# The routed feed-forward of layer 2 as one pipeline of 18 steps, and its gates split in three before they are turned

## The chip, the cores and the metric

The kernel runs on one core of a Trainium2 chip. The metric is the device time of one execution in microseconds (us), lower is better. A core has five engines that run side by side and wait for each other on semaphores: PE (TensorE: matrix products and turns into PSUM, with its weight loads, PEld), DVE (VectorE), ACT (ScalarE), POOL (GpSimd) and SP, which issues most of the transfers.

## What is computed

Four layers of gated cross-attention with a feed-forward each, on 2 batches of 512 tokens of 128 channels, in fp32. The change touches the two feed-forwards that have a router: that of layer 1 and, above all, that of layer 2. Cut to them, the reference is:

```python
# layer 1: every token weighs 16 experts; rw is [tokens, 16]
rw = _gating(hidden_states, sim_matrix, gates)
q = einsum('bte,bted->btd', rw, einsum('btc,ecd->bted', hidden_states, q_proj))   # k, v alike
...
# layer 2: 2 shared experts, and the best 4 of 16 routed ones
shared = einsum('tse,she->th', gelu(einsum('th,seh->tse', xt, shared_up)), shared_down)
probs = softmax(xt @ router_w.T)
gate = zeros_like(probs).at[..., topk_i].add(topk_p)          # 4 of 16 are not zero
act = gelu(einsum('th,reh->tre', xt, routed_up)) * gate[:, :, None]
routed = einsum('tre,rhe->th', act, routed_down)
x = x + tanh(g_ffn[2]) * (shared + routed)
```

Before it stands `x = x + tanh(g_xattn[2]) * attention(layernorm(x), ctx)`, after it the attention of layer 3.

## The kernel before, in words

The kernel is written engine by engine in plain order: for each engine a function per piece of work, and a block at the end (`scalar`, `vector`, `tensor`, `gpsimd`) that calls them in the order in which the engine runs them. Nothing is scheduled by a tool; each piece waits on semaphore counts. The parts follow each other: weights made ready, attention of layers 0 and 1 in 64 units, the routed feed-forward of layer 1 (`pe_f1_qkv` and what follows), the attention of layer 2 in 8 tiles of 128 tokens, its feed-forward (`pe_f2`, `act_f2`, `dve_f2`), and the attention and feed-forward of layer 3.

**Attention of layer 2.** For a tile t: scores (L531), largest value, exp, weighting (L568, L569), turn (`pe_turn`, L578 and L579), values (`pe_pv`, L598 and L599, ten instructions), then X is updated on DVE (`dve_xupd`, L617). The sum of `pe_pv` has one PSUM bank, so the next tile's `pe_pv` waits for `dve_xupd`. Behind it the tile is normalised again for the feed-forward: `dve_f_stats`, `pool_f_ln`, `dve_f_apply`, then `pe_y` turns it (L914) and `act_y` copies it into `YT` (L920).

**Gates.** There are four: numbers m = 0, 1 (layer 1, batch 0 and 1) and m = 2, 3 (layer 2). Each is: four products for the logits (`pe_logits`, L938, after the four tiles of its batch are in YT), a chain of small DVE operations with an exp on ACT in its middle (`dve_gate1a`, `dve_gate1b`, `dve_gate2a`, `dve_gate2b`), which leaves the weights RW as [128 tokens, 4, 16] in fp32. Then they are turned so that tokens lie along the row: `pe_rwT` (four fp32 turns, L948, 16 x 512), `act_rwT` copies that to `t3c` (L955), and t3c is split into three bf16 parts whose sum is the fp32 value, at partitions 0, 32 and 64 of T3. For m = 0, 1 and 3 POOL makes the parts (`pool_t3`, four operations on 16 x 512) and DVE copies them to T3 (`dve_t3_place`, L981 to L983); for m = 2 DVE makes them in place (`dve_t3`, six operations, L989 to L997). The table GATE says in which step of the surrounding loop each piece stands. `pe_select` (L1070) then spreads the weights of one pair of experts over the partitions with one bf16 product from T3.

**Feed-forward of layer 2.** For each batch b there are nine steps k: k = 0 is the pair of shared experts, k = 1 to 8 the eight pairs of routed ones. A step is an up product of 512 tokens (`up`, L1369, into bank 0 or 1), Gelu on ACT (L1412, into one of two buffers), for k > 0 the select and a multiplication on DVE (L1429), and a down product of four pieces (`down`, L1382) that adds into bank 5. On PE the loop issues up(k+1), select(k+1), down(k), so one up product stands ahead of the down products. In the source `pe_f2` is called once per batch: the ups of the second batch start when the first batch has issued its last down, and the first down of the second batch waits until DVE has emptied bank 5 (`dve_xupd_batch`, L1318).

At its start the call for batch 0 has the rest of the attention woven in (`rest2`): the turns of the tiles 5, 6 and 7 and gate 2. Gate 3 stands in its steps 0 to 7 (`gate(..., 2, 1, k)`). In steps 3 to 6 of batch 1, `first3` prepares the first tile of layer 3 (L660 and L690 on PE). ACT needs one table of functions for Exp and another for Gelu; a change loads a table.

Of the kernel before, what the change touches and what calls it, by code (L numbers as in the profile page):

```python
# [78 lines left out]
def build(nc, x, w128, w96, rows, mask, cf32, cbf, out):  # L79
# [64 lines left out]
    t3a = sb("t3a", [NE, SEQ])  # L144
    t3b = sb("t3b", [NE, SEQ], BF16)
# [23 lines left out]
    def row(name):  # L169
# [25 lines left out]
             "y_psum", "y_sb", "sq", "sqs", "rns", "lg_psum", "gate", "gate_act", "rw_ready", "rwt_psum", "t3_step", "t3_pool", "t3_ready",  # L195
# [577 lines left out]
    def nothing(eng, l, t):  # L773
        pass

    GATE = {1: (24, 26, 28), 2: (10, 11, 12)}

    GATE = {(1, 0): dict(norm=22, logits=24, a=(24, 25, 26), exp=26, b=(28,), turn=31, place=34),  # L780
            (1, 1): dict(norm=0, logits=4, a=(4, 5, 6), exp=7, b=(9,), turn=11, place=15),
            (2, 0): dict(norm=0, logits=11, a=(11,), exp=12, b=(12, 12), turn=13, place=13),
            (2, 1): dict(norm=0, logits=0, a=(0,), exp=1, b=(2, 3), turn=5, place=7)}

    def gate(eng, kind, l, b, i):

        if (l, b) not in GATE:
            return
        at = GATE[(l, b)]
        m = 2 * (l - 1) + b  # L790
        if i == at["norm"] and kind == "pool" and l == 1:
            pool_f1_norm(eng, b)
        if i == at["logits"] and kind == "pe":
            pe_logits(eng, l, b)
        if kind == "dve":
            for part, when in enumerate(at["a"]):
                if i == when and l == 1:
                    dve_gate1a(eng, b, part)
                elif i == when:
                    dve_gate2a(eng, b)  # L800
            for part, when in enumerate(at["b"]):
                if i == when and l == 1:
                    dve_gate1b(eng, b)
                elif i == when:
                    dve_gate2b(eng, b, part)
        if i == at["exp"] and kind == "act":
            (act_gate1 if l == 1 else act_gate2)(eng, b)
        if i == at["turn"]:
            if kind == "pe":
                pe_rwT(eng, m)  # L810
            if kind == "act":
                act_rwT(eng, m)
            if kind == "pool" and m != 2:
                pool_t3(eng, m)
        if i == at["place"] and kind == "dve":
            (dve_t3 if m == 2 else dve_t3_place)(eng, m)
# [126 lines left out]

    def pe_rwT(pe, m):
# [4 lines left out]
        mm.then_inc(S["rwt_psum"], 1)  # L949

    def act_rwT(act, m):
        act.wait_ge(S["rwt_psum"], m + 1)
        if m >= 1:
            act.wait_ge(S["t3_ready"], m)
        act.activation(t3c[:, :], bank[6][0:NE, :], ACT.Copy).then_inc(S["rwt_sb"], 1)  # L955

    t3c = sb("t3c", [NE, SEQ])
    T3_READ = [0, 0, 2 * NE + 8, 2 * NE + 16]

    t3h = sb("t3h", [NE, SEQ], BF16)  # L960
# [24 lines left out]
    def dve_t3(dve, m):

        dve.wait_ge(S["rwt_sb"], m + 1)
        dve.wait_ge(S["r_psum"], T3_READ[m])
        dve.tensor_copy(T3[0:NE, m % 2, :], t3c[:, :])  # L989
        dve.tensor_copy(t3b[:, :], t3c[:, :]).then_inc(S["t3_step"], 1)  # L990
        dve.wait_ge(S["t3_step"], 1)
        dve.tensor_tensor(t3a[:, :], t3c[:, :], t3b[:, :], ALU.subtract).then_inc(S["t3_step"], 1)
        dve.wait_ge(S["t3_step"], 2)
        dve.tensor_copy(T3[32:32 + NE, m % 2, :], t3a[:, :])
        dve.tensor_copy(t3b[:, :], t3a[:, :]).then_inc(S["t3_step"], 1)
        dve.wait_ge(S["t3_step"], 3)
        dve.tensor_tensor(T3[64:64 + NE, m % 2, :], t3a[:, :], t3b[:, :], ALU.subtract).then_inc(S["t3_ready"], 1)  # L997
# [47 lines left out]
    def dve_gate1b(dve, b):  # L1045
# [7 lines left out]
        dve.tensor_tensor(RW[b][:, :, :], wgt, col[2][:, :, :].to_broadcast([P, TPB, NE]), ALU.mult).then_inc(S["rw_ready"], 1)  # L1053
# [12 lines left out]
    def pe_select(pe, r, sel, t3):  # L1066
        pe.wait_ge(S["t3_ready"], t3)
# [263 lines left out]
    def dve_gate2b(dve, b, part):  # L1331
# [8 lines left out]
        if part == 1:  # L1340
# [8 lines left out]
            dve.tensor_tensor(RW[b][:, :, :], gt[2][:, :, :], gt[3][:, :, :], ALU.subtract).then_inc(S["rw_ready"], 1)  # L1349
# [8 lines left out]
    def rest2(eng, kind):  # L1358

        for i in (TILES + 5, TILES + 6):  # L1360
            ahead(eng, kind, 2, i)
            gate(eng, kind, 2, 0, i)

    def pe_f2(pe, b):
        def up(k):
            n = NUP * b + k
            if n >= 2:
                pe.wait_ge(S["gelu_ready"], n - 1)
            pe.matmul(bank[n % 2][:, :], w("up", 128, 128 * k), YT[:, b, 1:], start=True, stop=True).then_inc(S["up_psum"], 1)  # L1369

        def down(k):
            n = NUP * b + k
# [14 lines left out]
        if b == 0:  # L1387
            rest2(pe, "pe")
        for k in range(NUP):
            if k + 1 < NUP:  # L1390
                up(k + 1)
                if k == 0:
                    down(0)
                pe_select(pe, R2 + 8 * b + k, sel2[:, k, :], 2 + b + 1)
            if k:
                down(k)
            if b == 0:
                gate(pe, "pe", 2, 1, k)
# [473 lines left out]
```

## Time and profile before

| | |
|---|---|
| device time, median of 3 runs | 559.65 us (556.47 to 559.81) |
| the profiled execution: device time | 558.94 us |
| the profiled execution: span from first to last instruction | 557.1 us |
| so outside the span | 1.84 us |
| busy share: PE, DVE, ACT, POOL | 92%, 61%, 49%, 21% |
| mean granted clock of TensorE | 0.976 of 2.4 GHz |
| first up product of layer 2's feed-forward | at 408.50 us |
| first scores of layer 3 (behind its last down product) | at 457.95 us |

The profile is one execution; times in its views count from the start of the span. In the timeline a row is a start, a duration, engine, line, operation, output and inputs, and in brackets how long the engine was idle before and what ended that. PEld rows are weight loads, which run ahead of the products; a PE row's duration includes the latency to the result, so what PE gives to an instruction is read from the distance between starts, or from the chain of waits, which counts each moment once.

### The profile page before, as it was taken

The numbers are of one execution on the slowest core, as the hardware profiler recorded it, in microseconds if no ns is written. First come the engines' busy times: TensorE is split into PE (matmuls) and PEld (weight loads), VectorE is DVE, ScalarE is ACT, GpSimd is POOL, SyncE is SP. The second block draws the span as 40 slices with busy tenths as digits, with TensorE's granted clock in tenths as the row PEclk, the third lists the DMA queues.
The fourth block names the chain that finished last, engine by engine and source line by source line (L and its number), as shares of the span: only waits on it lengthen the run. The fifth ranks groups of instructions, "written<-read, shape, count | busy, mean of one in ns | idle before, by whom it ended". The sixth has DMA issues, their size and how long they took to land.

```text
span 557.1 us, 11246 instructions
## 1 busy us (share of the span) xinstructions
PE 514.0 (92%) x4002; PEld 353.2 (63%) x4002; DVE 341.7 (61%) x959; ACT 270.5 (49%) x954; POOL 118.4 (21%) x248
## 2 busy tenths in 40 slices
PE   7999899999999999997988889897979998999987
PEld 3555488888888888774323334676856554666663
DVE  1365578888998888876542333377963335566642
ACT  2556688787777778673010113206832332344431
POOL 1000112111214113112120002534210201244243
PEclk9999899999999999999998899999977999999998
DMA  8900400000000000000000000000000000000000
GB/s 245 323 2 2 151 2 2 1 1 2 2 1 2 0 2 2 0 4 0 0 1 1 0 1 1 0 1 2 1 0 2 1 1 0 4 1 3 10 14 21
DMA packets 5287, 11.23 MB, mean 20 GB/s; under 512 B 912, under 2 KB 3312, under 8 KB 4848
## 3 DMA queue, kind: packets, MB, share of 16 engines
q1 hardware_dynamic: 4416, 9.88, 5.4%
q10 hardware_dynamic: 816, 0.64, 0.4%
q8 instruction: 33, 0.54, 0.4%
q14 instruction: 22, 0.18, 0.1%
HBM read 9.99 MB, written 0.52 MB: 19 GB/s over the span
## 4 chain that ended last, share of the span: by engine, by line
PE 78%; DVE 11%; issue 5%; ACT 4%; DMA 1%; POOL 1%; SPq 0%; POOLq 0%; DVEq 0%; ACTq 0%
PE psum L531 12%; PE psum L598 10%; PE psum L578 5%; PE psum L1115 5%; PE psum L1458 4%; PE psum L1122 3%; PE psum L1382 3%; PE psum L1533 3%; PE psum L599 2%; PE psum L1369 2%; PE psum L1070 2%; PE psum L1297 2%; PE psum L274 2%; PE psum L295 2%; PE psum L309 2%
## 5 line engine op out<-in xcount | busy, mean ns | idle before, releaser
L556 ACT ACTIVATE E<-psum,nm 128x154 f32<-128x154 f32 x288 | 110.0, 395 | 49.2 <-DVE nm L546 25.1
L531 PE MATMUL psum<-G,xT 128*128 128x308 f32 x256 | 83.8, 435 | 1.0 <-ACT xT L674 0.7
L598 PE MATMUL psum<-VOM,PT 128*128 128x128 f32 x576 | 76.3, 275 | 0.5 <-DVE X L617 0.3
L598 PEld LDWEIGHTS psum<-VOM,PT 128*128 128x128 f32 x576 | 70.0, 192 | 0.9 <-DVE X L617 0.9
L556 ACT ACTIVATION_READ_ACCUMULATOR E<-psum,nm 128x1 f32 x288 | 60.5, 210 | 0.0
L568 DVE TENSOR_TENSOR NM<-E,rr 128x512 f32<-128x512 f32 x72 | 50.9, 707 | 2.5
L585 ACT ACTIVATE PT<-psum 128x640 f32<-128x640 f32 x72 | 50.5, 702 | 2.7 <-PE psum L579 2.7
L531 PEld LDWEIGHTS psum<-G,xT 128*128 128x128 f32 x256 | 42.5, 193 | 12.3 <-issue 6.8
L578 PE MATMUL psum<-cf_sb,NM 128*128 128x128 f32 x288 | 43.8, 274 | 4.7 <-DVE NR L569 2.7
L578 PEld LDWEIGHTS psum<-cf_sb,NM 128*128 128x128 f32 x288 | 33.9, 141 | 20.2 <-issue 8.9
L1115 PE MATMUL psum<-w_sb 128*128 128x512 f32 x64 | 36.0, 648 | 9.5 <-DVE w_sb L1138 9.5
L213 POOL TENSOR_SCALAR ve<-mv 128x1 f32<-128x1 f32 x40 | 7.8, 194 | 151.9 <-DVE mv L209 151.0
L541 DVE TENSOR_REDUCE nm<-psum 128x4 f32<-128x616 f32 x40 | 31.9, 797 | 13.1 <-PE psum L531 12.3
L1464 DVE TENSOR_REDUCE nm<-psum 128x4 f32<-128x616 f32 x32 | 25.3, 791 | 10.7 <-PE psum L1458 10.5
L541 DVE TENSOR_REDUCE nmr<-psum 128x4 f32<-128x616 f32 x32 | 25.5, 797 | 10.4 <-PE psum L533 9.7
L235 POOL TENSOR_SCALAR vef<-mvf 128x1 f32<-128x1 f32 x32 | 6.4, 201 | 109.5 <-DVE mvf L230 109.5
L1138 DVE TENSOR_TENSOR w_sb<-YT,psum 128x512 f32<-128x512 f32 x32 | 21.2, 683 | 12.1 <-PE psum L1070 12.0
L1458 PE MATMUL psum<-G,qT 64*128 64x308 f32 x128 | 25.2, 471 | 3.1 <-DVE nm L1464 1.7
L599 PE MATMUL psum<-VOR,PT 128*128 128x128 f32 x144 | 27.8, 275 | 0.0
L1382 PEld LDWEIGHTS psum<-w_sb 128*128 128x128 f32 x144 | 20.2, 208 | 11.3 <-DVE w_sb L1429 6.8
L1070 PE MATMUL psum<-T,cb_sb 96*128 96x512 bf16 x64 | 25.3, 401 | 1.1 <-DVE T L983 0.7
L1429 DVE TENSOR_TENSOR w_sb<-w_sb,psum 128x512 f32<-128x512 f32 x16 | 10.8, 687 | 23.4 <-ACT w_sb L1412 18.1
(265 smaller groups left out, 984.8 us busy)
## 6 DMA issues: line engine op xcount, KB each, us to landing
w_sb<-in_w SPq DMA_DIRECT2D x1, 2056.0 KB, 7.4
w_sb<-in_w SPq DMA_DIRECT2D x1, 1610.0 KB, 13.6
w_sb<-in_w SPq DMA_DIRECT2D x7, 192.0 KB, 7.1
w_sb<-in_w SPq DMA_DIRECT2D x4, 256.0 KB, 7.1
w_sb<-in_w SPq DMA_DIRECT2D x1, 1024.0 KB, 10.3
cb_sb<-in_cbf SPq DMA_DIRECT2D x1, 992.0 KB, 14.4
X<-in_x SPq DMA_DIRECT2D x1, 512.0 KB, 12.5
rows_sb<-in_rows ACTq DMA_DIRECT2D x1, 396.0 KB, 4.8
```

Of the source, the lines that this page charges most:

```text
L531: mm = pe.matmul(dst, lhs, G[l % 2][:, t // TPB, h:h + 2, :], start=True, stop=(l != 1))
L541: last = dve.tensor_reduce((nmr if l == 1 else nm)[:, u % 2, :].rearrange("p (i h) -> p i h", i=2), psum[:, 2 * (u % 2):2 * (u % 2) + 2, 0 ...
L556: a = act.activation(E[:, u % 2, j, 0:KEYS], sview(u)[j // 2][:, (j % 2) * KEYS:(j % 2 + 1) * KEYS], ACT.Exp, bias=nm[:, u % 2, j:j + 1], ...
L568: dve.tensor_tensor(NM[:, u % 2, :, :], E[:, u % 2, :, 0:P], r.to_broadcast([P, 4, P]), ALU.mult)
L578: pe.transpose(bank[4][:, j * P:(j + 1) * P], NM[:, u % 2, j, :], ident)
L585: act.activation(PT[:, u % 2, :, :], psum[:, 4:6, :].rearrange("p b q -> p (b q)")[:, 0:5 * P].rearrange("p (j q) -> p j q", j=5), ACT.Cop ...
L598: pe.matmul(o, PT[:, u % 2, j, :], VOM[l % 2][:, t // TPB, 4 * g + j, :], start=(g == 0 and j == 0), stop=False)
L599: pe.matmul(o, PT[:, u % 2, 4, :], VOR[l % 2][:, t // TPB, g, :], start=False, stop=(g == UNITS[l] - 1)).then_inc(S["pv"], 1)
L1070: pe.matmul(rbank(r)[:, :], sel, T3[:, (t3 - 1) % 2, :], start=True, stop=True).then_inc(S["r_psum"], 1)
L1115: pe.matmul(bank[4][:, :], w("qk", 128, 128 * e), weighted[r % 4], start=(e == 0), stop=(e == NE - 1))
L1382: mm = pe.matmul(bank[5][:, i * C:(i + 1) * C], src[:, i * P:(i + 1) * P], w("down", 128, 128 * k), start=(k == 0 and i == 0), stop=(k == ...
L1458: mm = pe.matmul(bank[i][:, 0:2 * KEYS], qT[r, t % 2, :], K3[t // TPB][r, 2 * g:2 * g + 2, :], start=True, stop=True)
```

## The change

It does three things.

1. **Split first, turn then (all four gates).** DVE splits RW into three bf16 parts while tokens still lie on the 128 partitions (`dve_split`: four operations on 128 x 64, into RW3, 96 columns of which 48 are used). PE turns the three parts in one go (four bf16 turns of 96 columns, L947), and ACT copies the result straight into T3 (L956). `pool_t3`, `dve_t3`, `dve_t3_place`, t3c and the entries `turn`/`place` on POOL and DVE go; `pe_select` waits for ACT's copy.
2. **Gate 2 sooner.** The last three rounds of layer 2's attention loop are written out by hand (`a2_tail`). The logits of gate 2 stand ahead of the values of tile 6; on DVE the whole gate and its split stand ahead of the normalisation of tiles 6 and 7. The Gelu table is loaded by a dummy operation on one column behind the copy of tile 4. The turns of tiles 5, 6 and 7 move into steps 0, 1 and 2 of the feed-forward (`f2_side`).
3. **One loop of 18 steps.** Steps n = 0 to 17 run over both batches. Up products have three banks (0, 1, 4) and three output buffers and stand two steps ahead. Batch 1 adds into bank 7, so it needn't wait for bank 5 to be emptied. Gate 3 stands at n = 4 (logits, exp), 6, 7 (rest, split) and 8 (turn).

Its core (what goes is in the functions shown above):

```diff
+    def dve_split(dve, m):
+        src, parts = RW[m % 2][:, :, :], [RW3[:, m % 2, :, 32 * i:32 * i + NE] for i in range(3)]
...
+        dve.tensor_copy(parts[0], src).then_inc(S["t3_step"], 1)
+        dve.wait_ge(S["t3_step"], 3 * m + 1)
+        dve.tensor_tensor(left[:, :, :], src, parts[0], ALU.subtract).then_inc(S["t3_step"], 1)
+        dve.wait_ge(S["t3_step"], 3 * m + 2)
+        dve.tensor_copy(parts[1], left[:, :, :]).then_inc(S["t3_step"], 1)
+        dve.wait_ge(S["t3_step"], 3 * m + 3)
+        dve.tensor_tensor(parts[2], left[:, :, :], parts[1], ALU.subtract).then_inc(S["rw_ready"], 1)
...
-            mm = pe.transpose(bank[6][0:NE, i * P:(i + 1) * P], RW[m % 2][:, i, :], ident)
+            mm = pe.transpose(rwT_psum[:, i * P:(i + 1) * P], RW3[:, m % 2, i, :], identb)
...
-        act.activation(t3c[:, :], bank[6][0:NE, :], ACT.Copy).then_inc(S["rwt_sb"], 1)
...
+        act.activation(T3[:, m % 2, :], rwT_psum, ACT.Copy).then_inc(S["rwt_sb"], 1)
...
-        pe.wait_ge(S["t3_ready"], t3)
+        pe.wait_ge(S["rwt_sb"], t3)
...
+    def a2_tail(eng, kind):
+        if kind == "pe":
+            pe_y(eng, 2, 3)
+            pe_turn(eng, 2, 7, 0)
+            pe_logits(eng, 2, 0)
+            pe_pv(eng, 2, 6, 0)
+            pe_y(eng, 2, 4)
+            pe_pv(eng, 2, 7, 0)
...
+    up_bank = [bank[0], bank[1], bank[4]]
+    up_out = [ge[:, 0, :], ge[:, 1, :], PCT[:, 0, :]]
+    down_bank = [bank[5], bank[7]]
...
+        up(0)
+        up(1)
+        pe_rwT(pe, 2)
+        for n in range(NF2):
+            if n + 2 < NF2:
+                up(n + 2)
+            b, k = divmod(n + 1, NUP)
+            if k and n + 1 < NF2:
+                pe_select(pe, r2(n + 1), sel2[:, k - 1, :], 3 + b)
+            down(n)
+            f2_side(pe, "pe", n)
```

How the rows move, at three places. First PE from the last turn of layer 2's attention to the first down product. Before (L598/L599 are values, L914 a turn of a tile, L938 logits, L948 the turn of the gate, L1369 up, L1382 down, L1070 select):

```order
L579 MATMUL psum<-cf_sb,NR 128x128
L598 MATMUL psum<-VOM,PT 128x128 x4
L599 MATMUL psum<-VOR,PT 128x128
L914 MATMUL psum<-cf_sb,xf 128x128
L598 MATMUL psum<-VOM,PT 128x128 x4
L599 MATMUL psum<-VOR,PT 128x128
L914 MATMUL psum<-cf_sb,xf 128x128
L938 MATMUL psum<-w_sb,YT 128x16 x4
L914 MATMUL psum<-cf_sb,xf 128x128
L1369 MATMUL psum<-YT,w_sb 128x512
L914 MATMUL psum<-cf_sb,xf 128x128
L948 MATMUL psum<-cf_sb,RW 16x128 x4
```

And the same place now (L921 logits, L897 a turn of a tile, L1395 up, L947 the turn of the gate, L1030 select, L1408 down):

```order
L579 MATMUL psum<-cf_sb,NR 128x128
L921 MATMUL psum<-w_sb,YT 128x16 x4
L598 MATMUL psum<-VOM,PT 128x128 x4
L599 MATMUL psum<-VOR,PT 128x128
L897 MATMUL psum<-cf_sb,xf 128x128
L598 MATMUL psum<-VOM,PT 128x128 x4
L599 MATMUL psum<-VOR,PT 128x128
L1395 MATMUL psum<-YT,w_sb 128x512 x2
L947 MATMUL psum<-cb_sb,RW 96x128 x4
L1395 MATMUL psum<-YT,w_sb 128x512
L1030 MATMUL psum<-T,cb_sb 128x512
L1408 MATMUL psum<-w_sb 128x128 x4
```

The logits moved ahead of the values of tiles 6 and 7, and two up products instead of one stand ahead of the gate's turn. Second, DVE behind gate 2's chain. Before, the split stands behind the turn:

```order
L1346 MATCH_REPLACE gt<-mr,gt 128x16 x4
L1349 TENSOR_TENSOR RW<-gt 128x64
L989 CAST T<-t3c 16x512
L990 CAST t3b<-t3c 16x512
L992 TENSOR_TENSOR t3a<-t3c,t3b 16x512
L994 CAST T<-t3a 16x512
L995 CAST t3b<-t3a 16x512
L997 TENSOR_TENSOR T<-t3a,t3b 16x512
L1429 TENSOR_TENSOR w_sb<-w_sb,psum 128x512
```

Now it stands ahead of it, and the normalisation of the last tiles follows (L228, L230, L247):

```order
L1306 MATCH_REPLACE gt<-mr,gt 128x16 x4
L1309 TENSOR_TENSOR RW<-gt 128x64
L933 CAST RW<-RW 128x4x16
L935 TENSOR_TENSOR left<-RW 128x64
L937 CAST RW<-left 128x4x16
L939 TENSOR_TENSOR RW<-left,RW 128x4x16
L228 BN_STATS st6f<-X 128x6
L230 BN_AGGR mvf<-st6f 128x2
L247 TENSOR_SCALAR xf<-X,mvf,rstdf 128x128
```

Six operations on 16 x 512 behind the turn became four on 128 x 64 ahead of it. Third, PE where the batches change. Before:

```order
L948 MATMUL psum<-cf_sb,RW 16x128 x4
L1369 MATMUL psum<-YT,w_sb 128x512
L1070 MATMUL psum<-T,cb_sb 128x512
L1382 MATMUL psum<-w_sb 128x128 x4
L1369 MATMUL psum<-YT,w_sb 128x512
L1070 MATMUL psum<-T,cb_sb 128x512
L1382 MATMUL psum<-w_sb 128x128 x8
L1369 MATMUL psum<-YT,w_sb 128x512 x2
```

Now gate 3 is turned behind the last down product of batch 0, with two ups of batch 1 already issued:

```order
L1395 MATMUL psum<-YT,w_sb 128x512
L1408 MATMUL psum<-w_sb 128x128 x4
L947 MATMUL psum<-cb_sb,RW 96x128 x4
L1395 MATMUL psum<-YT,w_sb 128x512
L1030 MATMUL psum<-T,cb_sb 128x512
L1408 MATMUL psum<-w_sb 128x128 x4
```

The two downs in a row and the two ups in a row are gone; the turn of the gate stands one step later.

## Rows read from the trace of the kernel before

**Rows 1.** The page: busy time and shares; granted TensorE clock in 40 slices.
```profile
PE 514.0 (92%) x4002; PEld 353.2 (63%) x4002; DVE 341.7 (61%) x959; ACT 270.5 (49%) x954; POOL 118.4 (21%) x248
...
PEclk9999899999999999999998899999977999999998
```
**Rows 2.** Windows: stretch, its us, busy us by engine, granted clock, DMA.
```profile
410.64:424.28 13.64, 12.41 (x37) 8.28 (x38) 5.55 (x18) 5.24 (x9) 0.00 (x0) 0.50 0.00 1
...
438.06:457.95 19.89, 18.69 (x104) 12.44 (x102) 6.82 (x12) 7.28 (x13) 1.19 (x3) 1.00 0.00 1
```
**Rows 3.** Chain of waits (start, us, what): a steady step, and L690's pair.
```profile
445.20 0.86 PE psum L1369 x2
446.06 0.22 PE psum L1070
446.28 0.89 PE psum L1382 x8
...
454.02 0.24 PE psum L690 x2
```
**Rows 4.** Waits from 402 to 458 us: total us, times, longest.
```profile
PEld psum L1382 <- DVE w_sb L1429: 6.8, 10, 1.6
```
**Rows 5.** Timeline: from layer 2's last tiles to the first select.
```profile
402.57 0.28 ACT L920 ACTIVATE YT<-psum 128x128 f32<-128x128 f32 x1 [0.52 <-PE psum L914]
...
402.98 1.06 PE L598 MATMUL psum<-VOM,PT 128*128 128x128 f32 x8
...
404.30 0.35 DVE L617 SCALAR_TENSOR_TENSOR X<-psum,tg,X 128x128 f32<-128x128 f32 x1 [0.67 <-PE psum L599]
...
406.66 1.03 PE L938 MATMUL psum<-w_sb,YT 128*128 128x16 f32 x8 [0.46 <-ACT YT L920]
...
411.51 0.53 PEld L948 LDWEIGHTS psum<-cf_sb,RW 128*16 128x16 f32 x4 [2.28 <-DVE RW L1349]
...
416.31 0.61 PE L1070 MATMUL psum<-T,cb_sb 96*128 96x512 bf16 x1 [0.36 <-DVE T L997]
```
**Rows 6.** Chain of waits: gate 2 on DVE (first, middle, last), gate 3's turn.
```profile
407.73 0.23 DVE col L1328
...
409.15 0.23 DVE col L1336
...
411.23 0.24 DVE RW L1349
...
431.32 0.45 PE psum L948 x4
```
**Rows 7.** Timeline: copies, table load, and operations like those of the split.
```profile
409.14 1.28 ACT L1412 ACT_TABLE_LOAD   x1
...
412.57 0.59 ACT L955 ACTIVATE t3c<-psum 16x512 f32<-16x512 f32 x1 [1.37 <-PE psum L948]
...
465.02 0.20 DVE L1474 CAST NR<-nm 128x64 bf16<-128x64 f32 x1
...
465.25 0.23 DVE L1476 TENSOR_TENSOR NR<-nm,NR 128x64 bf16<-128x64 f32 x1
```
**Rows 8.** Timeline: the end of the feed-forward.
```profile
452.87 0.97 PEld L1382 LDWEIGHTS psum<-w_sb 128*128 128x128 f32 x8 [1.26 <-DVE w_sb L1429]
...
457.95 0.79 PE L1458 MATMUL psum<-G,qT 64*128 64x308 f32 x4
```
**Rows 9.** Timeline: layer 1's attention while POOL splits gate 0.
```profile
250.93 1.15 POOL L971 TENSOR_TENSOR t3a<-t3c,t3h 16x512 f32<-16x512 f32 x1
...
251.04 1.59 DVE L568 TENSOR_TENSOR NM<-E,rr 128x512 f32<-128x512 f32 x1
...
253.27 0.42 PEld L578 LDWEIGHTS psum<-cf_sb,NM 128*128 128x128 f32 x4 [1.92 <-DVE NR L569]
...
254.53 0.69 DVE L568 TENSOR_TENSOR NM<-E,rr 128x512 f32<-128x512 f32 x1
```
**Rows 10.** Timeline: layer 1's feed-forward, first select from gate 1.
```profile
287.61 0.39 PE L1070 MATMUL psum<-T,cb_sb 96*128 96x512 bf16 x1 [0.71 <-DVE T L983]
```

More of the change, by code:

```diff
@@ L774, in nothing @@
         pass
[L776 to L783, printed above, removed]
+    GATE = {(1, 0): dict(norm=22, logits=24, a=(24, 25, 26), exp=26, b=(28,), turn=31),
+            (1, 1): dict(norm=0, logits=4, a=(4, 5, 6), exp=7, b=(9,), turn=11)}
     def gate(eng, kind, l, b, i):
@@ L796, in gate @@
             for part, when in enumerate(at["a"]):
-                if i == when and l == 1:
+                if i == when:
                     dve_gate1a(eng, b, part)
[L799 to L805, printed above, removed]
-        if i == at["exp"] and kind == "act":
[L807 to L816, printed above, removed]
+            if i in at["b"]:
+                dve_gate1b(eng, b)
+        if i == at["exp"] and kind == "act":
+            act_gate1(eng, b)
+        if i == at["turn"] and kind == "pe":
+            pe_rwT(eng, b)
+        if i == at["turn"] and kind == "act":
+            act_rwT(eng, b)
     def tile_at(l, i, at):
@@ L1356, in build @@
     NUP = 9
[L1358 to L1372, printed above, removed]
+    def a2_tail(eng, kind):
[6 more added lines that the diff above has]
+            pe_pv(eng, 2, 7, 0)
+        if kind == "act":
+            act_y(eng, 2, 3)
+            act_pt(eng, 2, 7, 0)
+            act_gate2(eng, 0)
+            act_y(eng, 2, 4)
+            eng.activation(table[:, :], half[:, :], ACT.Gelu)
+        if kind == "dve":
+            dve_xupd(eng, 2, 5)
+            dve_f_stats(eng, 2, 5)
+            dve_f_apply(eng, 2, 4)
+            dve_gate2a(eng, 0)
+            dve_xupd(eng, 2, 6)
+            dve_gate2b(eng, 0, 0)
+            dve_gate2b(eng, 0, 1)
+            dve_f_stats(eng, 2, 6)
+            dve_f_apply(eng, 2, 5)
+            dve_xupd(eng, 2, 7)
+            dve_f_stats(eng, 2, 7)
+            dve_f_apply(eng, 2, 6)
+        if kind == "pool":
+            for t in (5, 6, 7):
+                pool_f_ln(eng, 2, t)
@@ L1386, in pe_f2 @@
         up(0)
[L1387 to L1398, printed above, removed]
-            first3(pe, "pe", b, k)
-    def act_f2(act, b):
-        for k in range(NUP):
-            n = NUP * b + k
+        up(1)
@@ L1755, in _ @@
             f1_second(act, "act")
-            attention([2], act, "act", -1, 5)
-            for b in range(B):
-                act_f2(act, b)
+            attention([2], act, "act", -1, 1)
+            a2_tail(act, "act")
+            act_f2(act)
             attention3(act, "act")
@@ L1775, in _ @@
             dve.memset(mr[:, :, :], -1.0)
[L1776 to L1778 removed]
+            attention([2], dve, "dve", -1, 1)
+            a2_tail(dve, "dve")
+            dve_f2(dve)
             attention3(dve, "dve")
@@ L1791, in _ @@
             f1_second(pe, "pe")
-            attention([2], pe, "pe", -1, 5)
-            for b in range(B):
-                pe_f2(pe, b)
+            attention([2], pe, "pe", -1, 1)
+            a2_tail(pe, "pe")
+            pe_f2(pe)
             attention3(pe, "pe")
```

178 lines of the change are left out of this document (92 added, 86 removed).

## The prediction

> **What bounds the kernel now.** I read the page first: PE is busy 92% of the span, and its granted clock dips in slices 22, 23, 30, 31 of 40 [rows 1]. So PE sets the time, and what is to be won is PE's waits and its low clock. Next the windows of the stretch that is rewritten. From 410.64 to 424.28 the granted clock is 0.50, that is 1.2 instead of 2.4 GHz, all 13.64 us, while PE is busy for 12.41 of them [rows 2]: here every product costs double. In the second batch the clock is 1.00 [rows 2].
>
> Then the chain of waits. A step of the steady part is one piece of PE behind the other: up 0.86, select 0.22, down 0.89, so 1.97 us with no wait [rows 3]. Two ups ahead instead of one can't make such a step shorter. What they can remove are the disturbed steps: the weight loads of the downs waited 6.8 us for the multiplication on DVE in ten places [rows 4], one of them 1.26 us [rows 8].
>
> Last the timeline of the start [rows 5]. The fourth tile is in YT at 402.57 + 0.28 = 402.85, but the logits of gate 2 start only at 406.66; the gate's turn follows at 411.51, its load after 2.28 us of idling; the first select stands at 416.31. Within this row of waits, at 410.64, the clock fell. Eighteen steps of 1.97 are 35.5 us; from 402.98 (PE free behind the last turn of the attention) to 457.95 (layer 3) it took 55.0 [rows 5, 8]. That gap is where the change works.
>
> **The change, part by part.** I lay its PE order out on the old time axis, from 402.98, with old durations at full clock.
>
> *Gate 2 sooner.* Logits 402.98 (their tile is there since 402.85); eight instructions like a down's, 0.89, so PE is free at 403.87; the result comes 407.73 − 406.66 = 1.07 after the start, at 404.05 [rows 5, 6]. The values of tile 6 are now behind them: 403.87, ten instructions of 0.11, to 404.98, and the turn of tile 4 to 405.10. X is updated 404.30 − 402.98 = 1.32 after their start, at 405.19, for 0.35 [rows 5]; the values of tile 7 run 405.59 to 406.70. Two ups: 408.42. On DVE the first two gate operations and the exp are done by 404.9, the rest of the chain (409.15 to 411.47, 2.32 [rows 6]) follows the update of X at 405.54, to 407.88.
>
> *The split.* The trace has no such operation, but two pairs just like it: a cast of 128 x 64 to bf16 takes 0.20, the subtraction 0.23, and the one starts 0.23 after the other [rows 7]. Four cost 2 x 0.23 + 2 x 0.26 = 0.98. So the gate can be turned at 408.93: PE idles 0.5 us. The turn was 0.45 in fp32 [rows 6]; in bf16 with six times the columns I take 0.3 (bounds 0 and 0.45). Its copy into T3 is 0.59, as the old copy of 512 columns [rows 7], and ends near 410.07; up(2) covers that on PE until 410.09. First select 410.13 instead of 416.31, first down over at 411.24.
>
> *The table.* The dummy loads Gelu's table behind the copy of tile 4, about 405.6 to 406.9 at 1.28 [rows 7], ahead of the first Gelu near 407.8. The Trainium skill, ScalarE: Activation LUTs (What ACT_TABLE_LOAD costs), adds a drain of 1.38 to that load, 2.66 a switch; the row here is 1.28 and the Gelu behind it follows at once, so I see no drain. By the page the sum would be some 0.2 us longer.
>
> *The loop.* Steps 1 and 2 carry a turn of a tile (0.12, half of what L690's pair of such pieces took [rows 3]): 415.54 after step 2, 419.48 after step 4. Logits of gate 3: 420.37. ACT then waits for DVE's gate (0.49), does the exp and loads two tables; I find the Gelu of step 7 done near 423.3 and its product at 424.1, when PE wants it at 425.4. Two ups ahead hide this; with one ahead it would be late. Step 7 ends at 426.28, step 8 has no select: 428.03. Now what is late next: DVE multiplies for step 8 until 426.3, then has the second half of gate 3 (1.58 of the 2.32) and the split (0.98), so the turn can't start before 428.95. PE idles 0.9, turns for 0.3: 429.23. Steps 9 to 15 take 13.79: 443.02. Layer 3's first tile adds 0.36: 443.38. Steps 16 and 17 have no up: 1.11, and 0.89 behind a short wait for the last multiplication: 445.5. Layer 3 starts there instead of at 457.95: **−12.4 us**, of which about half is the low clock's.
>
> *Gates 0 and 1.* POOL's split of gate 0 lies on layer 1's attention: beside it the weighting took 1.59, three us later 0.69, and PE's turn waited 1.92 [rows 9]. That POOL work goes. The turn gains at least 0.9, at most the whole 1.92; ACT's exps end close behind, so I take **−1.1**. The select that waited 0.71 for the three copies of gate 1 [rows 10] can go at once: **−0.7**. Two turns at 0.3 for 0.45: **−0.3**. Against this DVE gets 0.98 ahead of its next work in each; PE waits for DVE at both places at times. Bounds 0 and 2.0 together, I take **+0.5**, since DVE has idle time of some tenths behind both. The zeroing of RW3 on POOL lies in the start-up and costs nothing: POOL is busy for 21% [rows 1] and first needed much later.
>
> Sum: −12.4 − 1.1 − 0.7 − 0.3 + 0.5 = −14.0. The profiled execution took 558.94 us, so 544.9. It stands 0.7 below the median of the three runs.
>
> **The rivals.** *A: the clock falls all the same.* PE still waits 0.5 us ahead of gate 2's turn and 0.9 ahead of gate 3's. If a low stretch as long as the old one follows, it costs half of 13.64, 6.8 us [rows 2]: 551.7. For it: the old one came after a row of waits hardly longer each, and with PE busy 91% it still lasted 13.64 us. Against it: from 402.98 to 411.24 I count 1.0 us idle in 8.3, while the old order has 2.28 in one piece [rows 5]; and the second batch keeps clock 1.00 with a wait of 1.26 in it [rows 2, 8]. The Trainium skill, TensorE: Matmul & The Clock Gate (Part 4: PE-mode transpose), says that turns don't count as activity for the clock, which speaks for this rival, as the tail holds many; the page has its full digit, 9, in slice 19 [rows 1], where around 252 us turns stand among products and PE idles. 0.13.
>
> *B: the depth does not do what it says.* The multiplications come late as before, for select and multiplication are still only one step ahead and only the up moved. Then the 6.8 us of rows 4 stay: 551.7. For it: ten of those waits name DVE, not the up. Against it: DVE's own wait there is for ACT's Gelu, which waits for the up. 0.10.
>
> *C: slower than before.* One mechanism: the clock falls at the wait for gate 2's turn and stays at 1.2 GHz. A step is then 3.94 in place of 1.97. Eight low steps eat up the 14.0 us, eleven make the kernel slower by over 1%; all eighteen give 580. For it: the old low stretch did not end while PE was busy [rows 2]. Against it: that one covered some four steps and ended. 0.03.
>
> **How the numbers follow.** Forecast 0.70, A 0.13, B 0.10, C 0.03; 0.04 for other losses that leave it within 1%. Predicted: 544.9 us. The forecast's own range is 542 to 548: the bounds of the weighting (0.8 more gain), of the split (0.5 more gain, 1.5 more loss), of the turns, and the two dips in slices 22 and 23, each of which may go, move or double when everything ahead shifts by a microsecond or two; at most 20% of a slice of 13.9 us at half rate, 1.4 us each. With A and B it reaches from 541.5 to 552.0. A measurement of this kernel can tell about 1% from no change, so faster means below 554.05: forecast, A and B with a little of the latter two lost, 0.88; same 0.08; slower 0.04.
>
> **What would show it.** Granted clock 1.00 from the logits of gate 2 to layer 3. First select of layer 2 about 6 us sooner against the last turn of the attention, 7.2 us behind that turn's end. Steps of 1.97 on PE with no wait for DVE, but for 0.5 and 0.9 us ahead of the two gate turns. About 42.5 us from the last turn of the attention to the first scores of layer 3, instead of 55.0. The weighting beside gate 0 at 0.69 throughout. The prediction is wrong if the low stretch is there again, or if PE's waits for the multiplication still sum to over 5 us, or if DVE's split delays layer 1's attention by more than a microsecond.

## The result, and the profile after

The changed kernel takes 544.42 us (median of 4 executions, 544.05 to 544.52) against 559.70 for the kernel before (556.47 to 559.81): ratio of the means 0.974, 95% interval 0.970 to 0.978. Forecast were 544.9 us and 541.5 to 552.0. That is close, but two terms of the sum were not what they were called, and on a second chip the same pair gave medians of 545.17 against 553.57, ratio of the means 0.983 (0.976 to 0.990). There, two of the seven executions of the kernel before (562.60 and 562.90 us, at a mean granted clock of 0.970) are over 1.5% above its fastest and are left out. The other five have clocks of 0.985 to 0.994, while the profiled one, on which the forecast was built, has 0.976. The gain depends on which of them one compares with.

| profiled execution | before | after |
|---|---|---|
| device time, of it outside the span | 558.94, 1.84 us | 544.47, 2.47 us |
| span | 557.1 us | 542.0 us |
| mean granted clock | 0.976 | 0.994 |
| first up product of layer 2 | 408.50 | 404.27 |
| first select of layer 2 | 416.31 | 407.49 |
| first scores of layer 3 | 457.95 | 442.97 |

The page of after (share of the span; granted clock in 40 slices), beside [rows 1]: PE is busy for 11 us less, and of the digits below 9 in slices 5, 22, 23, 30, 31 and 40 only that of slice 23 is left; a new one stands in slice 1, the start-up.

```profile
PE 503.2 (93%) x3997; PEld 348.5 (64%) x4002; DVE 337.3 (62%) x960; ACT 271.7 (50%) x955; POOL 107.8 (20%) x236
...
PEclk8999999999999999999999899999999999999999
```

The timeline of after, from the last turn of layer 2's attention to layer 3 (start, us, in brackets the idle time and what ended it), beside [rows 5, 8]:

```profile
400.19 0.27 PE L579 MATMUL psum<-cf_sb,NR 128*128 128x128 f32 x1
...
406.31 0.17 PEld L947 LDWEIGHTS psum<-cb_sb,RW 128*96 128x96 bf16 x2 [0.99 <-DVE RW L939]
...
406.31 0.42 PE L947 MATMUL psum<-cb_sb,RW 128*96 128x128 bf16 x4 [0.16 <-DVE RW L939]
...
407.49 0.38 PE L1030 MATMUL psum<-T,cb_sb 96*128 96x512 bf16 x1
...
426.26 0.42 PE L947 MATMUL psum<-cb_sb,RW 128*96 128x128 bf16 x4 [0.73 <-DVE RW L939]
...
442.97 0.79 PE L1481 MATMUL psum<-G,qT 64*128 64x308 f32 x4
```

The weight load for gate 2's turn waits 0.99 us instead of 2.28, and PE itself idles 0.16 there; at the turn of gate 3 it idles 0.73. The windows of this stretch (us, busy us of PE, PEld, DVE, ACT, POOL, granted clock), cut at the first select and at the second turn, and the sum:

```profile
400.19:407.49 7.30, 6.75 (x42) 4.55 (x41) 5.53 (x32) 4.50 (x8) 1.43 (x4) 1.00 0.01 2
407.49:426.26 18.77, 18.05 (x108) 13.15 (x107) 9.53 (x36) 9.03 (x15) 0.94 (x3) 1.00 0.01 1
426.26:442.97 16.71, 16.71 (x101) 12.24 (x101) 6.76 (x12) 6.91 (x12) 1.20 (x3) 1.00 0.00 0
sum 42.78, PE 41.50 PEld 29.94 DVE 21.82 ACT 20.44 POOL 3.56; mean PE 13.83 PEld 9.98 DVE 7.27 ACT 6.81 POOL 1.19
```

The clock is 1.00 throughout, and PE idles 42.78 − 41.50 = 1.28 us. In the kernel before the same two landmarks are 457.95 − 402.87 = 55.08 apart, by [rows 8] and this row of its timeline:

```profile
402.87 0.27 PE L579 MATMUL psum<-cf_sb,NR 128*128 128x128 f32 x1
```

The chain of waits of after shows the step at the length of [rows 3], 0.87 + 0.21 + 0.90 = 1.98:

```profile
415.00 0.86 PE psum L1395 x2
415.87 0.22 PE psum L1030
416.08 0.89 PE psum L1408 x8
```

On DVE and ACT the timeline of after shows the new operations at the durations that [rows 7] gave, and the table load at 1.28 with no time behind it; the weighting beside gate 0 (L568) takes 0.69 where [rows 9] had 1.59:

```profile
251.85 0.69 DVE L568 TENSOR_TENSOR NM<-E,rr 128x512 f32<-128x512 f32 x1
...
403.00 1.28 ACT L1333 ACT_TABLE_LOAD   x1
...
404.29 0.20 ACT L1333 ACTIVATE table<-half 128x1 f32<-128x1 f32 x1
...
405.31 0.20 DVE L933 CAST RW<-RW 128x64 bf16<-128x64 f32 x1
...
405.54 0.23 DVE L935 TENSOR_TENSOR left<-RW 128x64 f32<-128x64 f32 x1
```

### The profile page after: what moved, and what is told of

Its sections match the earlier page's. It is cut to its first block, busy times and chain, and to the rows that moved or that the text cites. A ratio compares the mean times of both kernels' runs of the same rounds, so it can differ in the third digit from the quotient of the medians.

```text
span 542.0 us, 11228 instructions
## 1 busy us (share of the span) xinstructions
PE 503.2 (93%) x3997; PEld 348.5 (64%) x4002; DVE 337.3 (62%) x960; ACT 271.7 (50%) x955; POOL 107.8 (20%) x236
## 4 chain that ended last, share of the span: by engine, by line
PE 80%; DVE 10%; issue 4%; ACT 3%; DMA 1%; POOL 1%; SPq 0%; POOLq 0%; DVEq 0%; ACTq 0%
PE psum L531 12%; PE psum L598 10%; PE psum L578 5%; PE psum L1075 5%; PE psum L1481 4%; PE psum L1556 3%; PE psum L1082 3%; PE psum L1408 3%; PE psum L599 3%; PE psum L1395 2%; PE psum L274 2%; PE psum L1030 2%; PE psum L1257 2%; PE psum L295 2%; PE psum L309 2%
## 5 line engine op out<-in xcount | busy, mean ns | idle before, releaser
L531 PE MATMUL psum<-G,xT 128*128 128x308 f32 x256 | 82.2, 428 | 1.8 <-ACT E L556 1.0
L598 PE MATMUL psum<-VOM,PT 128*128 128x128 f32 x576 | 76.4, 275 | 0.5 <-DVE X L617 0.4
L598 PEld LDWEIGHTS psum<-VOM,PT 128*128 128x128 f32 x576 | 70.0, 192 | 1.0 <-DVE X L617 1.0
L568 DVE TENSOR_TENSOR NM<-E,rr 128x512 f32<-128x512 f32 x72 | 50.0, 694 | 2.5
L1098 DVE TENSOR_TENSOR w_sb<-YT,psum 128x512 f32<-128x512 f32 x32 | 21.2, 683 | 11.2 <-PE psum L1030 10.9
L599 PE MATMUL psum<-VOR,PT 128*128 128x128 f32 x144 | 27.8, 275 | 0.0
L1030 PE MATMUL psum<-T,cb_sb 96*128 96x512 bf16 x64 | 24.4, 386 | 0.0
L1539 ACT ACTIVATE VOM<-psum 128x1024 f32<-128x1024 f32 x16 | 15.5, 1021 | 16.2 <-PE psum L1523 16.2
L1075 PEld LDWEIGHTS psum<-w_sb 128*128 128x128 f32 x64 | 11.0, 194 | 18.9 <-DVE w_sb L1098 15.6
## 6 DMA issues: line engine op xcount, KB each, us to landing
w_sb<-in_w SPq DMA_DIRECT2D x1, 1610.0 KB, 13.9
```

What stands on the lines that cost most here:

```text
L531: mm = pe.matmul(dst, lhs, G[l % 2][:, t // TPB, h:h + 2, :], start=True, stop=(l != 1))
L568: dve.tensor_tensor(NM[:, u % 2, :, :], E[:, u % 2, :, 0:P], r.to_broadcast([P, 4, P]), ALU.mult)
L598: pe.matmul(o, PT[:, u % 2, j, :], VOM[l % 2][:, t // TPB, 4 * g + j, :], start=(g == 0 and j == 0), stop=False)
L599: pe.matmul(o, PT[:, u % 2, 4, :], VOR[l % 2][:, t // TPB, g, :], start=False, stop=(g == UNITS[l] - 1)).then_inc(S["pv"], 1)
L1030: pe.matmul(rbank(r)[:, :], sel, T3[:, (t3 - 1) % 2, :], start=True, stop=True).then_inc(S["r_psum"], 1)
L1075: pe.matmul(bank[4][:, :], w("qk", 128, 128 * e), weighted[r % 4], start=(e == 0), stop=(e == NE - 1))
```

## Experiments

Each ratio is that of the mean times, against executions of the kernel before on the same chip. The measure of most experiments is the time from the last turn of layer 2's attention to layer 3's first scores ("the stretch", 55.08 before, 42.78 after), read from each profile, since the whole time moves by several us with the clock. Each stretch is that of one profiled execution.

### What the low clock cost

**Filled waits.** The kernel before, with products into a bank that nobody reads in PE's waits; nothing else changes.

```diff
         if i == at["logits"] and kind == "pe":
+            if (l, b) == (2, 0):
+                pe_warm(eng, bank[3], 2)
...
+                if m == 2:
+                    pe_warm(eng, bank[3], 8)
                 pe_rwT(eng, m)
...
                     down(0)
+                    if b == 0:
+                        pe_warm(pe, bank[3], 6)
```

> The kernel before with 16 products of 128 x 512 in bf16 added into a bank that nobody reads, placed in PE's waits ahead of gate 2's logits (2), its turn (8) and its first select (6). My theory, that half of the gain in layer 2's feed-forward is the clock's and the fall stems from the waits: granted clock 1.00 from 403 to 458 us and 553. Rival, that the stretch of low clock comes anyway or costs nothing because DVE's chain sets the time there: 558.5 or more.

554.27 us, ratio 0.997 (0.994 to 1.000). The windows from the last turn to the first select and on to layer 3, then the row of waits that answers to [rows 4] (L1386 is the down there, L1435 the multiplication):

```profile
400.52:413.54 13.02, 11.05 (x67) 7.07 (x66) 8.77 (x37) 6.20 (x11) 2.35 (x6) 1.00 0.00 1
413.54:452.02 38.48, 35.63 (x199) 24.21 (x200) 15.26 (x42) 13.36 (x23) 4.68 (x7) 1.00 0.01 1
...
PEld psum L1386 <- DVE w_sb L1435: 8.0, 11, 1.6
...
409.16 0.60 PE L952 MATMUL psum<-cf_sb,RW 128*16 128x128 f32 x4 [0.15 <-DVE RW L1353]
...
413.54 0.39 PE L1074 MATMUL psum<-T,cb_sb 96*128 96x512 bf16 x1 [0.73 <-DVE T L1001]
```

The clock held, and the stretch took 51.50. The filling itself holds nothing up: behind it PE still idles 0.15 us ahead of the turn and 0.73 ahead of the select (the last two lines, of the timeline), and the logits start 3.78 us behind the last turn (3.79 before). So the low clock cost 55.08 − 51.50 = 3.6 us, not 6.8: at full clock the weight loads of the old order wait more for the multiplication (8.0 us instead of 6.8), and ahead of the first select it waits for DVE's chain as before (13.02 instead of 13.44). Halving a slow PE's time is not won where another engine comes next.

**Split alone.** Part 1 of the change on the kernel before: `dve_split`, `pe_rwT`, `act_rwT` and the wait in `pe_select` as in the changed kernel, `pool_t3`, `dve_t3`, `dve_t3_place` out, order and loop as they were.

> The kernel before with part 1 of the change alone (split on DVE first, then turn; for all four gates). My theory, that the low clock stretch behind gate 2 stems from PE's waits and not from the split: 1.3 us off at gate 0, 0.9 in layer 1's feed-forward, about 1 in layer 2's, together some 3 us, so 556.5, and the low stretch of about 13.6 us behind 410 us is still there (PE now waits for the turn 0.98 longer). Rival, that the split alone carries the gain because the first select comes sooner: 550 or less, no low stretch.

553.51 us, ratio 0.996 (0.992 to 1.000). PE waits for the turn (timeline; L959 here), and the clock falls during that wait (windows):

```profile
408.48 0.66 PE L959 MATMUL psum<-cb_sb,RW 128*96 128x128 bf16 x4 [2.92 <-DVE RW L951]
...
407.00:413.90 6.90, 5.42 (x21) 4.24 (x21) 1.87 (x7) 2.60 (x4) 0.00 (x0) 0.51 0.00 0
```

The stretch is 53.40 (398.81 to 452.21). As expected the split does not remove the low stretch, but this one is about half as long.

**Split alone, filled.** Both together (2, 8 and 2 filling products).

> The kernel before with part 1 (split first) and with 12 products into an unread bank in PE's waits, so that the clock stays up and part 1 alone is seen in layer 2's feed-forward. From the last turn of the attention to layer 3 the filled kernel before took 51.5 us and the changed one 42.8. My theory, by which split, early gate, depth and joined batches each carry a part: 49.5 to 50. Rival, that the split is neutral there (shorter behind the turn, longer ahead of it): 51 to 52.

552.11 us in one execution. The windows:

```profile
399.99:412.17 12.18, 9.95 (x63) 6.70 (x62) 6.67 (x35) 5.42 (x11) 2.36 (x6) 1.00 0.01 1
412.17:451.26 39.09, 35.73 (x201) 24.01 (x199) 15.34 (x43) 14.15 (x24) 1.19 (x3) 1.00 0.01 1
...
410.14 0.59 ACT L972 ACTIVATE T<-psum 96x512 bf16<-96x512 bf16 x1 [1.82 <-PE psum L963]
...
411.74 0.59 PE L1587 MATMUL psum<-cb_sb 128*128 128x512 bf16 x2
412.17 0.38 PE L1046 MATMUL psum<-T,cb_sb 96*128 96x512 bf16 x1
```

51.27 against 51.50: the rival was right, or nearly. In layer 2 the split on its own is worth 0.2 us by this: it wins 0.8 ahead of the first select and loses 0.6 behind it. Here, though, the last filling holds PE up. The copy into T3 (L972, in the timeline under the windows) is over at 410.73, and the two products (L1587) take PE from 411.74 to the select at 412.17. Without these 0.43 us the split may be worth up to 0.7; a run without them was not made.

### What the parts of the new order carry

Each of these undoes one thing in the changed kernel; in the profiles of all four the clock of the stretch is 1.00.

**Gate 2 late.**

```diff
-            pe_logits(eng, 2, 0)
             pe_pv(eng, 2, 6, 0)
...
             pe_pv(eng, 2, 7, 0)
+            pe_logits(eng, 2, 0)
...
-            dve_gate2a(eng, 0)
             dve_xupd(eng, 2, 6)
-            dve_gate2b(eng, 0, 0)
-            dve_gate2b(eng, 0, 1)
...
             dve_f_apply(eng, 2, 6)
+            dve_gate2a(eng, 0)
+            dve_gate2b(eng, 0, 0)
+            dve_gate2b(eng, 0, 1)
```

> The changed kernel with only gate 2 put back: its logits behind the values of tile 7, its DVE work behind the normalisation of tiles 6 and 7. The turn of gate 2 comes about 2.6 us later and PE idles for 2.5 to 3 us in one piece. My theory: the clock falls as it did before, so 2.5 + 6.8, about 553.5. Rival, that the wait is only a wait: clock 1.00 there and 547.

548.05 us, ratio 0.987 (0.983 to 0.992). The timeline, and the windows to and behind the first select:

```profile
411.24 0.42 PE L947 MATMUL psum<-cb_sb,RW 128*96 128x128 bf16 x4 [2.79 <-DVE RW L939]
...
402.62:412.42 9.80, 6.67 (x42) 4.54 (x41) 6.24 (x34) 4.29 (x8) 2.36 (x6) 1.00 0.01 2
412.42:447.91 35.49, 34.76 (x210) 25.40 (x209) 15.86 (x44) 15.93 (x27) 1.19 (x3) 1.00 0.01 1
```

My theory fell here. PE idles 2.79 us in one piece, about as long as the 2.92 of the split alone, and the clock stays. The stretch is 45.29: 2.5 us for the early gate, and no low clock.

**One step ahead.**

```diff
-            if n + 2 < NF2:
-                up(n + 2)
+            if n and n + 1 < NF2:
+                up(n + 1)
...
-            if n + 2 < NF2:
-                gelu(n + 2)
+            if n and n + 1 < NF2:
+                gelu(n + 1)
```

> The changed kernel with up products one step ahead instead of two (from step 1 on); three banks, the second sum bank and the order of the gates stay. My theory: the exp of gate 3 with its two table loads (2.8 us on ACT) and the second half of gate 3 on DVE come through to PE: 2 to 4 us more, about 547.5, with waits of downs for the multiplication in steps 6 to 9. Rival, that the depth is worth nothing and only the bank and the order count: 544.4 within 0.5.

546.38 us, ratio 0.984 (0.980 to 0.989). The waits of the stretch, and the turn of gate 3 in the timeline:

```profile
PEld psum L1408 <- DVE w_sb L1449: 2.9, 5, 1.2
...
428.64 0.42 PE L947 MATMUL psum<-cb_sb,RW 128*96 128x128 bf16 x4 [1.25 <-DVE RW L939]
```

The stretch is 45.36 (401.31 to 446.67), so the second step ahead is worth 2.6 us. The downs' waits for the multiplication, gone from after's list of waits, are back, and the turn waits 1.25 instead of 0.73 with one up product less done ahead of it.

**Batches apart.** In the changed kernel the ups 9 and 10 are left out of steps 7 and 8 and stand behind the turn of gate 3, with their Gelus.

> The changed kernel with the loop cut between the batches: the first two up products of batch 1 stand behind the turn of gate 3, no longer two steps ahead. My theory: PE's wait ahead of that turn grows by the two products, 2 x 0.86, and nothing takes it back: 1.7 us more, 44.5 from the last turn to layer 3, 546 in all at the same clock. Rival, that the joined loop is worth nothing because gate 3 sets the time there: within 0.4 us.

545.09 us, ratio 0.982 (0.976 to 0.989). The timeline at gate 3's turn:

```profile
427.31 0.42 PE L947 MATMUL psum<-cb_sb,RW 128*96 128x128 bf16 x4 [1.38 <-DVE RW L939]
```

The stretch is 43.78 (401.95 to 445.73): 1.0 us, not 1.7. Without the two ups PE reaches the last select of batch 0 sooner, so DVE does too, and the turn comes 25.4 us behind the attention's last turn (401.95) instead of 26.1: 0.7 of the 1.7 comes back.

**One sum bank.** `down_bank = [bank[5], bank[5]]`, and the first down of batch 1 waits for DVE's update of batch 0.

> The changed kernel with both batches summed in bank 5 again, so that the first down of batch 1 waits until DVE has emptied it. My theory: DVE reaches that update (0.75) right behind the split of gate 3, at 426.3, and PE wants the down only at 427.8, behind the turn and two products: nothing, 544.4 within 0.5. Rival, that the second bank carries a part of the gain of its own: the batch switch costs about 1 us as it did before, 545.5.

544.88 us, ratio 0.983 (0.977 to 0.988); the stretch is 42.79 (401.62 to 444.41). The second bank carries nothing: DVE's update stands right behind the split of gate 3, before PE wants the bank.

### POOL beside gate 0

In the changed kernel four POOL operations on tiles that nothing uses, behind gate 0's turn.

```diff
+        if i == at["turn"] and kind == "pool" and b == 0:
+            eng.wait_ge(S["rwt_sb"], 1)
+            eng.tensor_copy(pb[0][:, :], pa[0][:, :])
+            eng.tensor_tensor(pa[1][:, :], pa[0][:, :], pb[2][:, :], ALU.subtract)
+            eng.tensor_copy(pb[3][:, :], pa[0][:, :])
+            eng.tensor_tensor(pb[1][:, :], pa[0][:, :], pb[2][:, :], ALU.subtract)
```

> The changed kernel with four operations on POOL on tiles of 16 x 512 that nothing uses, of the kind that split gate 0 before, issued behind gate 0's turn. My theory, that POOL's work beside DVE slowed the weighting there: L568 takes up to 1.59 again, and the stretch from the 58th to the 63rd turn of the attention goes from 13.98 back to 15.2 us. Rival, that the gain at gate 0 came from the copies that DVE no longer makes or from the shorter turn: it stays at 13.98.

546.94 us, ratio 0.987 (0.982 to 0.992). The timeline (its lines are two higher: L570 is the weighting, L571 its second part, L580 the turn):

```profile
250.23 1.15 POOL L805 TENSOR_TENSOR pa<-pa,pb 16x512 f32<-16x512 f32 x1
...
250.40 1.53 DVE L570 TENSOR_TENSOR NM<-E,rr 128x512 f32<-128x512 f32 x1
...
251.85 0.67 DVE L571 TENSOR_TENSOR NR<-E,rr 128x104 f32<-128x104 f32 x1
...
252.57 0.66 PE L580 MATMUL psum<-cf_sb,NM 128*128 128x128 f32 x4 [1.76 <-DVE NR L571]
```

With POOL's work alone the weighting is slow again and PE waits 1.76. The stretch from the 58th to the 63rd turn (counted from 0) is 15.06 us (13.98 after, 15.23 before): 1.1 of the 1.25 us at gate 0 is POOL's. The Trainium skill, SBUF — State Buffer (Who interferes with whom), says that a DVE operation with both inputs in SBUF and a POOL operation that reads SBUF exclude each other, the later one waiting. The rows agree: DVE starts 0.17 behind POOL's, takes 1.53 instead of 0.69 (a wait until POOL's ends at 251.38 and then 0.69 would be 1.67), and POOL's keeps the 1.15 of [rows 9].

### When the clock falls

**The change again**, on the second chip.

> The changed kernel itself, so that it stands beside the next three on one chip. The executions of the kernel before spread by 6 us between a mean granted clock of 0.976 and 0.991. My theory: the change's waits in layer 2's feed-forward are too short to bring the long low stretch, so all executions lie within 2 us of 544.4 at a mean clock of 0.99 or more. Rival: it was luck, and some of its executions fall to 0.985 or less and 547 to 551 us.

545.17 us (540.65 to 546.49), ratio 0.983 (0.976 to 0.990), mean clocks 0.991 to 1.000. In none of the changed kernel's eight executions is the mean clock under 0.991, as expected, but they do not keep within 2 us: the fastest lies 5.8 us below the slowest. The short low spells outside the stretch come and go; this profile has one at a clock of 0.51 from 10.2 to 17.1 us, in the start-up, where the profile of after has only 3.4 us. Eight executions can't exclude a rare longer fall: of the kernel with one sum bank, whose stretch is the same, one of four took 552.90 us at a mean clock of 0.975.

**Turn delayed.** Eight unused multiplications on DVE in the middle of gate 2's chain.

```diff
             dve_gate2b(eng, 0, 0)
+            for i in range(8):
+                eng.tensor_tensor(ys[:, 0, :], ys[:, 1, :], ys[:, 1, :], ALU.mult).then_inc(S["delay"], 1)
+                eng.wait_ge(S["delay"], i + 1)
             dve_gate2b(eng, 0, 1)
```

> The changed kernel with eight multiplications of 128 x 512 on DVE (unused results) in the middle of gate 2's chain, some 0.75 us each, so that PE waits about 6 us for the turn. My theory, that the clock falls when PE idles long in one piece: 6 us for the wait and a low stretch of 7 to 14 us behind it, 3 to 7 us more, so 553 to 557. Rival, that a wait alone does not bring the clock down here: 550.5 and clock 1.00.

553.51 us, ratio 0.995 (0.991 to 0.999), mean clocks from 0.969 to 0.994. The timeline, and the window of the fall:

```profile
409.00 0.66 PE L947 MATMUL psum<-cb_sb,RW 128*96 128x128 bf16 x4 [5.96 <-DVE RW L939]
...
405.60:412.40 6.80, 3.40 (x12) 2.09 (x13) 5.14 (x27) 1.19 (x2) 1.58 (x4) 0.53 0.00 0
```

In this profile a wait of 5.96 us brings the clock down, as expected. The stretch is 50.06, 7.3 us more, in the profiled execution, which has the highest mean clock of the ten; half of its low stretch lies in the wait itself, where it costs nothing.

### A faster kernel

**Multiply first.** The changed kernel's list of waits shows 9.5 us of PE for the multiplication in layer 1's feed-forward (L1098). In batch 1 DVE does the slot of the small attention ahead of it. One edit:

```diff
-            elif e % 2:
-                dve_f1_slot(dve, 0, e // 2)
+            elif e and e % 2 == 0:
+                dve_f1_slot(dve, 0, e // 2 - 1)
```

> The changed kernel with one edit more, in batch 1 of layer 1's feed-forward: DVE multiplies for the next pair of experts before it does the slot of the small attention, not behind it. There PE waits 0.65 to 1.38 us for that multiplication in six places, some 6 us in all. My theory: these waits go and nothing else takes their place: 5 to 6 us less, 539. Rival: the slot, now 0.7 us later, holds up PE's next slot instead, and the time stays within 1 us of 544.4.

535.55 us, ratio 0.967 (0.962 to 0.971). The waits between the attention of layer 1 and that of layer 2 (total us, times, longest) and a low spell in the same stretch (window), of after:

```profile
PE psum L1075 <- DVE w_sb L1098: 9.5, 10, 1.4
...
308.40:311.60 3.20, 3.20 (x5) 0.81 (x3) 0.14 (x2) 0.00 (x0) 0.00 (x0) 0.50 0.00 0
```

And of this kernel, the waits and the whole stretch (from the 63rd turn of the attention to the next, the first of layer 2) in two windows; the last line is the same stretch in the kernel of *Turn delayed*:

```profile
PE psum L1075 <- DVE w_sb L1098: 3.3, 5, 1.3
...
255.60:314.00 58.40, 55.01 (x203) 20.61 (x202) 27.31 (x73) 7.65 (x23) 3.01 (x5) 1.00 0.00 1
314.00:373.24 59.24, 52.12 (x327) 35.08 (x326) 30.14 (x74) 15.28 (x52) 19.73 (x34) 1.00 0.00 1
...
254.26:378.22 123.96, 107.33 (x527) 56.49 (x526) 56.99 (x147) 22.96 (x75) 22.80 (x39) 1.00 0.00 1
```

The stretch takes 117.64 us instead of 125.71, 8.1 less. The waits give 6.2; the low spell that after had there is gone, and that is 1.6. The kernel of *Turn delayed* has the old order there and no low spell; against its 123.96 the order alone wins 6.3.

**Both.** In addition the first down ahead of gate 2's turn (`up(0), up(1), down(0), pe_rwT`), and in step 9 `up(11), pe_rwT, down(9), pe_select(10)`.

> The changed kernel with the earlier edit in layer 1's feed-forward (multiply ahead of the slot) and two more in layer 2's: the first down product stands ahead of gate 2's turn, and gate 3's turn behind the next up product, with the select of step 10 behind the down of step 9. PE waited 0.3 and 0.7 us ahead of these turns. My theory: both waits go, 1.0 less than with the first edit alone, 534.5, and 41.8 from the last turn to layer 3. Rival, that the later copy into T3 turns up as a wait for the select or the multiplication: 535.5 or more.

534.12 us, ratio 0.964 (0.956 to 0.972). The windows of the stretch:

```profile
391.68:399.61 7.93, 7.54 (x50) 5.51 (x49) 6.05 (x34) 4.51 (x8) 1.81 (x5) 1.00 0.01 2
399.61:433.44 33.83, 33.83 (x202) 24.34 (x201) 15.78 (x44) 15.72 (x27) 1.75 (x4) 1.00 0.00 1
```

41.76, and PE idles 0.39 us in it. Between this and the kernel with the first edit alone (ratios 0.967 and 0.964) the time does not tell; the profile does, by 1.0 us. Both beat the changed kernel.

## Why the prediction was right, and where it was not

The sum against the spans (557.1 − 542.0 = 15.1; "turn" is L579):

| term | forecast | in the two profiles | read from |
|---|---|---|---|
| layer 2's feed-forward | −12.4 | −12.30 | 55.08 to 42.78 |
| gate 0 | −1.1 | −1.25 | 58th to 63rd turn, 15.23 (240.72 to 255.95) to 13.98 (241.65 to 255.63) |
| gate 1 and two turns, with the split's price | −0.5 | −0.82 | 63rd turn to the first select from gate 1 (287.61, 286.47), 31.66 to 30.84 |
| low spell at 298 us gone | in the range | −1.54 | from that select to the last turn of layer 2's attention, 115.26 to 113.72 |
| start-up to the 58th turn | 0 | +0.93 | 240.72 to 241.65 |
| layer 3 and the end | 0 | −0.1 | rest |

The device time fell by 14.47, since 0.6 more lies outside the span.

**Right: laying out the new PE order with old durations.** Counted from the last turn, the forecast had the turn of gate 2 at 6.1, the first select at 7.3, the turn of gate 3 at 26.1 and layer 3 at 42.6 us. The profile has 6.1, 7.3, 26.1 and 42.8. The two idle times were forecast as 0.5 and 0.9, and are 0.16 and 0.73. A third short wait, ahead of the values of tile 7, was forecast as 0.49 and is 0.39. That this stretch is PE-bound but for such waits was the reading that carried everything.

**Wrong: "of which about half is the low clock's".** The 6.8 us were half of the low stretch [rows 2]. Filling the waits gave 3.6. The other 8.7 us (51.50 to 42.78) are the order's. Undone one at a time these are 2.5 for the early gate, 2.6 for the depth, 1.0 for joining the batches, 0 for the second bank; the split alone adds 0.2 to 0.7. Such parts need not add up, since one wait can hide another. By this count 2.0 to 2.4 us are no single edit's. By the windows they lie ahead of the first select, where the filled split has 12.18 (0.43 of it filling) and the late gate 9.80: there the turns of tiles 5 to 7 have moved into the steps and the first down behind the select, and a third up ahead of it. Some 0.4 us of this is work that only changed sides (0.89 and three times 0.12 against 0.86). The move was not tried alone.

The same error stands in rivals A and B, which both were priced at 6.8. For B that price was too high by its own rows: [rows 4] are waits of the weight loads, which run ahead, and PE itself idles less in the same stretch (total us, times, longest):

```profile
PE psum L1382 <- DVE w_sb L1429: 2.4, 4, 0.9
```

**A** asked for a fall at waits like those of before. The two kernels with 2.92 and 2.79 us of wait show that such a wait can bring it or not; 5.96 did in the profile. Why one of two like waits does is open. The Trainium skill, TensorE: Matmul & The Clock Gate (Part 1), says that the chip takes stock of the activity on a count of its own that does not start with the kernel; by that a like wait could meet it differently, and the spread of the mean clock between executions of one kernel (0.970 to 0.994 for the kernel before on the second chip) agrees with it. No run here proves it. **B** fell: the depth is worth 2.6, and the multiplications' waits are gone. **C** (a low clock through the steps) was not seen; the longest low stretch of a profile stayed the 13.64 us of the kernel before.

**Right, for its reason: gate 0.** 1.1 was forecast for POOL's conflict, 1.1 comes back with POOL's operations. **Not seen: the +0.5 for the split on DVE.** The terms without it sum to −2.1, and −1.25 − 0.82 = −2.07 came; so far as the sum shows, DVE's 0.98 us a gate were covered.

**By luck: the rest.** A low spell of 3.4 us at 298 went (−1.54), the part up to the 58th turn grew (+0.93), and 0.6 us more lies outside the span; the three nearly cancel. The range had such a dip at 1.4 us at most, and that was a misreading: a digit 8 can stand for a fifth of the speed missing over a slice of 13.9 us, 2.8 us. And the −14.0 belong to the execution that was profiled. A low stretch of 13.64 us alone brings the mean clock of 557.1 us down to 0.988, so executions of before with a mean of 0.991 (550.2 to 553.3 us of span on the other chips) had none as long. The −14.0 can't be carried over to them: off their times (552.2 to 555.6) it would give 538 to 542 us, and the changed kernel's median on the second chip is 545.17.

## What to carry to other kernels

Lay the new order of the bound engine out piece by piece on the old durations, and name what is late at each waiting point: that was exact to 0.2 us here. A low clock stretch in one profile can be an event of that execution alone: ask how often it comes, and book for it only what remains when the next engine's chain is laid beside it (here 3.6 of 6.8 us). And look for the same pattern elsewhere in the kernel: the largest gain of this study, 8.1 us in the trace, came from letting DVE multiply before it does something else, in a part that the change didn't touch.

## What the runs showed of the hardware

- Two waits of PE of 2.8 to 2.9 us at the same place in nearly the same program: one with the granted clock at 1.00, one with a fall to 0.51 for 6.9 us.
- Filling products into an unread bank kept the clock at 1.00 through the same waits, and at that place bought 3.6 us in the stretch; the whole time moved by 0.3%, within the noise (0.994 to 1.000).
- A weighting on DVE took 1.53 to 1.59 us instead of 0.69 when it met a subtraction on POOL, with tiles that nothing else uses as well.
- A load of ACT's table took 1.28 us and the next operation started at once (404.29 behind 403.00 + 1.28).
